# An adaLN transformer block on eight cores: a new order for the prologue

**Trace summary.** One profiled execution on the slowest core, in us unless ns is written; L12 is line 12 of the kernel. 1 busy time (PEld: TensorE's weight loads), 2 busy tenths in 40 slices (PEclk: granted clock), 3 DMA queues, 4 the chain that ended last, 5 costly groups with the idle time before them and its releaser, 6 DMA issues.

```text
span 4374.4 us, 63426 instructions; the slowest of 8 cores (4367.6 to 4374.4 us)
## 1 busy us (share of the span) xinstructions
PE 4160.8 (95%) x23536; PEld 2139.2 (49%) x23536; DVE 1754.1 (40%) x3294; ACT 923.5 (21%) x1008; POOL 244.1 (6%) x468
## 2 busy tenths in 40 slices
PE   0699999999998999899999999999999999999999
PEld 0466666666654444344444444444444444444444
DVE  6733333333323664145145145145145145135135
ACT  1344444554444443000000000000000000000000
POOL 1011111111100000000000000000000000000000
PEclk9899999999999999999999999999999999999999
DMA  9634444444316234648548548548648648637636
GB/s 208 149 49 62 45 64 66 62 59 57 40 39 144 89 115 88 115 141 228 89 138 230 95 137 222 103 135 215 112 127 220 116 118 224 120 109 224 128 97 212
DMA packets 152920, 545.50 MB, mean 125 GB/s; under 512 B 20784, under 2 KB 86576, under 8 KB 103728
## 3 DMA queue, kind: packets, MB, share of 16 engines
q0 software_dynamic: 66240, 184.58, 27.5%
q1 hardware_dynamic: 86384, 356.86, 26.9%
HBM read 574.65 MB, written 151.27 MB: 166 GB/s over the span
## 4 chain that ended last, share of the span: by engine, by line
PE 91%; DVE 3%; DMA 3%; issue 2%; ACT 1%; DVEq 0%; SPq 0%; ACTq 0%; POOLq 0%
PE PS L484 20%; PE PS L397 20%; PE PS L475 20%; PE PS L273 10%; PE PS L324 5%; PE PS L269 5%; PE PS L310 5%; PE PS L448 4%; DMA M<-wmod 1%; DVE M L763 1%; DMA M<-maskT 1%; PE PS L342 1%; DVE bnst L614 1%; ACT M L563 1%; DMA R<-x 0%
## 5 line engine op out<-in xcount | busy, mean ns | idle before, releaser
L484 PE MATMUL PS<-R 128*128 128x512 bf16 x4096 | 927.3, 379 | 14.2 <-DVE M L727 14.2
L475 PE MATMUL PS<-R 128*128 128x512 bf16 x4096 | 926.6, 379 | 2.6 <-DMA R<-wgu 2.6
L397 PE MATMUL PS<-M,R 128*128 128x512 bf16 x4096 | 894.3, 379 | 1.8 <-DVE R L732 1.8
L727 DVE TENSOR_TENSOR M<-PS,M 128x512 bf16<-128x512 f32 x256 | 177.1, 692 | 1441.9 <-PE PS L484 1402.2
L563 ACT ACTIVATE M<-PS,gtmp 128x1024 bf16<-128x1024 f32 x512 | 567.7, 1114 | 547.4 <-PE PS L310 547.4
L582 ACT ACTIVATE M<-PS 128x512 bf16<-128x512 f32 x256 | 152.7, 597 | 2464.7 <-PE PS L475 2443.8
L484 PEld LDWEIGHTS PS<-R 128*128 128x128 bf16 x4096 | 400.9, 98 | 499.0 <-issue 16.6
L475 PEld LDWEIGHTS PS<-R 128*128 128x128 bf16 x4096 | 400.8, 98 | 486.7 <-issue 5.5
L397 PEld LDWEIGHTS PS<-M,R 128*128 128x128 bf16 x4096 | 400.8, 98 | 485.2 <-issue 2.3
L273 PE MATMUL PS<-R,M 128*128 128x512 bf16 x2048 | 482.9, 380 | 0.0
L746 DVE TENSOR_TENSOR PS<-PS,M 128x512 f32<-128x512 f32 x512 | 358.1, 699 | 128.2 <-PE PS L397 126.1
(11 more groups left out here) (89 smaller groups left out, 1581.0 us busy)
## 6 DMA issues: line engine op xcount, KB each, us to landing
acc<-M SPq DMA_DIRECT2D x91, 1024.0 KB, 5.4
M<-acc SPq DMA_DIRECT2D x85, 1024.0 KB, 8.6
R<-wgu POOLq DMA_DIRECT2D x64, 1024.0 KB, 11.3
R<-acc SPq DMA_DIRECT2D x43, 1024.0 KB, 8.6
acc<-R SPq DMA_DIRECT2D x37, 1024.0 KB, 5.4
M<-wmod POOLq DMA_DIRECT2D x256, 128.0 KB, 3.6
M<-maskT SPq DMA_DIRECT2D x256, 128.0 KB, 5.1
M<-wd POOLq DMA_DIRECT2D x64, 512.0 KB, 16.6
```

What stands on the lines that cost most here:

```text
L397: mm = e.matmul(bank(4 + k % 4), hid[:, b, i * 128:(i + 1) * 128], wd[b][:, n * 512:(n + 1) * 512], start=(b == 0), stop=(b == GRP - 1))
L475: mm = e.matmul(bank(2 * (r % 2)), gu[b % 3][:, 0, dc, :], h2T[:, dc, strip * 512:(strip + 1) * 512], start=(dc == 0), stop=(dc == 15))
L484: mm = e.matmul(bank(2 * (r % 2) + 1), gu[b % 3][:, 1, dc, :], h2T[:, dc, strip * 512:(strip + 1) * 512], start=(dc == 0), stop=(dc == 15))
L727: e.tensor_mul(um[r % 2], bank(2 * (r % 2) + 1), mrep[r % 8]).then_inc(s_um, 1)
```

**Timings so far.**

| | us |
|---|---|
| median of the runs | 4390.94 |
| lowest | 4375.06 |
| profiled execution, its own time | 4376.05 |
| its span, slowest core | 4374.4 |
| spans of the eight cores | 4367.6 to 4374.4 |

**Task.**

```python
mod = (silu(c) @ wmod).reshape(8, 6, 1, 2048)      # c [8, 2048], wmod [2048, 6*2048]
sa, ca, ga, sb, cb, gb = (mod[:, j] for j in range(6))
ga, gb = (sign(g) * max(abs(g), 0.25) for g in (ga, gb))
h = layernorm(x) * (1 + ca) + sa                   # x [8, 2048, 2048] f32
x = x + ga * attention(h, w_qkv, w_out)            # 16 heads of 128
h = layernorm(x) * (1 + cb) + sb
x = x + gb * ffn(h)                                # 8192 wide; a router masks 64 blocks of 128, top 16
```

**Modification.** The 4096 columns of the modulation weights that the first layernorm needs come as an input of their own, laid out so that TensorE can take 128 x 128 blocks of them as weights: it sums them against silu(c) as a single moving column, 32 matmuls for each dc, and DVE copies the results out of PSUM. x has twelve buffers, and twelve tiles are loaded at the start. From the seventh of the 16 steps on, TensorE turns strips 0 to 2 column by column behind the sums, through two PSUM banks, and adds each column of strip 0 to its six fills, which stand in four banks of their own. Strips 1 and 2 are filled next, then strip 3 is turned and filled. ACT, not DVE, evicts the prologue's fills. wv and the first two wqk tiles are loaded after the twelfth weight tile. The replicated silu(c), needed by the attention stage's own modulation sums, is made after the last fill. The diff, cut (declarations, the alternation of small buffers and some changes of index are left out):

```diff
+def first_dcs(step):
+    return range((step - 6) * 8 // 5, (step - 5) * 8 // 5) if step >= 6 else ()
...
-    wmod_h = nc.dram_tensor("wmod", [6 * D, D], F32, kind="ExternalInput").ap()
+    wmp_h = nc.dram_tensor("wmod_first", [2 * D, D], F32, kind="ExternalInput").ap()
+    wmod_h = nc.dram_tensor("wmod", [4 * D, D], F32, kind="ExternalInput").ap()
...
-    hT = R1.rearrange("p (c t) -> p c t", c=16)
+    hT = R1.rearrange("p (s c t) -> p s c t", s=4, c=16)
...
+    x_a += [R1[:, 24576 + 4096 * j:28672 + 4096 * j].bitcast(F32) for j in range(2)]
+    x_a += [mf(59520, 2048), mf(67712, 2048)]
...
-    wm_p = [mb(4096 + 4096 * j, 2048) for j in range(8)]
-    c_rep = x_a[7]
+    wm_p = [mb(4096 + 4096 * j, 2048).rearrange("p (c j) -> p c j", c=16) for j in range(8)]
+    c_rep = x_a[4]
+    c_rows = parts[0:32, 0:128]
...
     def pe_x_tr(e, t, strip, dc):
-        if t >= 4:
-            e.wait_ge(s_ta if t % 2 == 0 else s_td, (t - 4) // 2 + 1)
+        bk = t % 4 if t >= 48 else t % 2
+        if t in (50, 51):
+            e.wait_ge(s_ue, 4)
+        elif t >= 2:
+            back = t - 4 if t >= 52 else t - 2
+            e.wait_ge(s_ta if t % 2 == 0 else s_td, back // 2 + 1)
         for k in range(4):
             i = 4 * strip + k
             if dc == 0:
                 e.wait_ge(s_xh, i + 1)
-            mm = e.matmul(bank(t % 4)[:, k * 128:(k + 1) * 128], x_a[i % 8][:, dc * 128:(dc + 1) * 128],
+            mm = e.matmul(bank(bk)[:, k * 128:(k + 1) * 128], x_a[i % 12][:, dc * 128:(dc + 1) * 128],
                           identf, start=(k == 0), stop=(k == 3), is_transpose=True)
         mm.then_inc(s_t, 1)
+    def pe_mod(e, dc):
+        if dc >= 2:
+            e.wait_ge(s_ca1, dc - 1)
+        for half in range(2):
+            m = 2 * dc + half
+            e.wait_ge(s_wmp[m % 8], 16 * (m // 8 + 1))
+            for kc in range(16):
+                mm = e.matmul(bank(6 + dc % 2)[:, half:half + 1], wm_p[m % 8][:, kc, :], silu_col[:, kc:kc + 1],
+                              start=(half == 0 and kc == 0), stop=(kc == 15), skip_group_check=True)
+        mm.then_inc(s_mod, 1)
+    def pe_first_fills(e, dc):
+        if dc == 0:
+            e.wait_ge(s_wv[0], 16)
+            e.wait_ge(s_wqk[0], 16)
+            e.wait_ge(s_wqk[1], 16)
+        e.wait_ge(s_ta if dc % 2 == 0 else s_td, 3 * dc // 2 + 1)
+        for k in range(4):
+            mm = e.matmul(bank(2 + k // 2)[:, (k % 2) * 256:(k % 2) * 256 + 256],
+                          hT[:, 0, dc, k * 128:(k + 1) * 128], wv[0][:, dc, :],
+                          start=(dc == 0 and k % 2 == 0), stop=(dc == 15), skip_group_check=True)
+            if dc == 15:
+                mm.then_inc(s_u, 1)
+        for k in range(2):
+            mm = e.matmul(bank(4 + k), wqk[k][:, dc, :], hT[:, 0, dc, :], start=(dc == 0), stop=(dc == 15))
+            if dc == 15:
+                mm.then_inc(s_u, 1)
...
     def pe(e):
         e.wait_ge(s_con, 4)
-        t = 0
-        for dc in range(NDC):
-            for strip in range(2):
-                pe_x_tr(e, t, strip, dc)
-                t += 1
-        u = 0
-        for strip in range(4):
-            if strip >= 2:
+        e.wait_ge(s_cc, 32)
+        e.matmul(bank(0)[:, 0:32], c_rows, identf[0:32, 0:32], start=True, stop=True, is_transpose=True
+                 ).then_inc(s_ct, 1)
+        e.wait_ge(s_silu, 1)
+        for step in range(NDC):
+            pe_mod(e, step)
+            for dc in first_dcs(step):
+                for strip in range(3):
+                    pe_x_tr(e, 3 * dc + strip, strip, dc)
+                if dc:
+                    pe_first_fills(e, dc - 1)
+        pe_first_fills(e, 15)
+        e.wait_ge(s_ca1, 16)
+        u = 6
+        for strip in range(1, 4):
+            if strip == 3:
                 for dc in range(NDC):
-                    pe_x_tr(e, t, strip, dc)
-                    t += 1
-            done = (32, 32, 48, 64)[strip]
-            e.wait_ge(s_ta, done // 2)
-            e.wait_ge(s_td, done // 2)
+                    pe_x_tr(e, 48 + dc, 3, dc)
+            e.wait_ge(s_ta, 32 if strip == 3 else 24)
+            e.wait_ge(s_td, 32 if strip == 3 else 24)
             for k in range(4):
                 pe_fill(e, u + k, "v", 0, 4 * strip + k, 0, 16)
             pe_fill(e, u + 4, "q", 0, strip, 0, 16)
             pe_fill(e, u + 5, "k", 0, strip, 0, 16)
             u += 6
+        e.wait_ge(s_ue, 24)
...
     def act_xhat(e, i):
-        act_root(e, i, s_var, s_rt)
+        if i in (0, 12):
+            act_root(e, i, s_var, s_rt)
+        if i not in (11, 15):
+            act_root(e, i + 1, s_var, s_rt)
         e.wait_ge(s_ln, i + 1)
-        e.activation(x_a[i % 8], x_a[i % 8], AF.Identity, scale=rstd[:, i:i + 1], bias=nmr[:, i:i + 1]
+        e.activation(x_a[i % 12], x_a[i % 12], AF.Identity, scale=rstd[:, i:i + 1], bias=nmr[:, i:i + 1]
                      ).then_inc(s_xh, 1)
     def act_x_ev(e, t, strip, dc):
         e.wait_ge(s_t, t + 1)
         e.wait_ge(s_ca1, dc + 1)
-        e.activation(hT[:, dc, strip * 512:(strip + 1) * 512], bank(t % 4), AF.Identity,
+        e.activation(hT[:, strip, dc, :], bank(t % 4 if t >= 48 else t % 2), AF.Identity,
                      scale=ca1[:, dc:dc + 1], bias=modv[:, dc:dc + 1]).then_inc(s_ta, 1)
+    def act_fill_ev(e, strip, j):
+        u = 6 * strip + j
+        e.wait_ge(s_u, u + 1 if strip else (2, 2, 4, 4, 5, 6)[j])
+        if strip:
+            src = bank(6 + u % 2)
+        else:
+            src = bank((2, 2, 3, 3, 4, 5)[j])[:, 256 * (j % 2) if j < 4 else 0:]
+        if j < 4:
+            e.activation(vv[0][:, 4 * strip + j, :, 0:128], src[:, 0:256].rearrange("p (a c) -> p a c", a=2),
+                         AF.Copy).then_inc(s_ue, 1)
+        else:
+            dst = (qT if j == 4 else kT)[0]
+            e.activation(dst[:, strip * 512:(strip + 1) * 512], src, AF.Copy).then_inc(s_ue, 1)
...
     def act(e):
+        e.wait_ge(s_ct, 1)
+        e.activation(silu_col, bank(0)[:, 0:16], AF.Silu).then_inc(s_silu, 1)
+        for i in range(12):
+            act_xhat(e, i)
+        for t in range(0, 48, 2):
+            act_x_ev(e, t, t % 3, t // 3)
+        for j in range(6):
+            act_fill_ev(e, 0, j)
+        for j in range(4):
+            act_fill_ev(e, 1, j)
+        act_xhat(e, 12)
+        act_fill_ev(e, 1, 4)
+        act_xhat(e, 13)
+        act_fill_ev(e, 1, 5)
+        act_fill_ev(e, 2, 0)
+        act_fill_ev(e, 2, 1)
+        act_xhat(e, 14)
+        act_fill_ev(e, 2, 2)
+        act_fill_ev(e, 2, 3)
+        act_xhat(e, 15)
+        act_fill_ev(e, 2, 4)
+        act_fill_ev(e, 2, 5)
+        for dc in range(0, 16, 2):
+            act_x_ev(e, 48 + dc, 3, dc)
+        for j in range(6):
+            act_fill_ev(e, 3, j)
         e.wait_ge(s_c, 16)
         e.activation(silu_rep, c_rep, AF.Silu).then_inc(s_silu, 1)
-        for i in range(8):
-            act_xhat(e, i)
-        for dc in range(NDC):
-            act_x_ev(e, 2 * dc, 0, dc)
-        for i in range(8, 12):
-            act_xhat(e, i)
-        for dc in range(0, 8, 2):
-            act_x_ev(e, 32 + dc, 2, dc)
-        act_xhat(e, 12)
-        for dc in range(8, 16, 2):
-            act_x_ev(e, 32 + dc, 2, dc)
-        for i in range(13, 16):
-            act_xhat(e, i)
-        for dc in range(0, 16, 2):
-            act_x_ev(e, 48 + dc, 3, dc)
...
     def dve(e):
         c = Chain(e, s_dv)
         e.memset(gtmp[:, 31:32], EXP_BIAS).then_inc(s_con, 1)
-        e.wait_ge(s_silu, 1)
-        t = 0
-        for m in range(32):
-            dc, half = divmod(m, 2)
-            if m % 3 == 0 and m // 3 < 8:
-                dve_stat(e, c, m // 3)
-            if m % 3 == 1 and m // 3 < 8:
-                dve_rstd(e, c, m // 3, s_var, s_rt, s_ln)
-            e.wait_ge(s_wmp[m % 8], 16 * (m // 8 + 1))
-            e.scalar_tensor_tensor(wm_p[m % 8], wm_p[m % 8], 1.0, silu_rep, OP.mult, OP.mult,
-                                   accum_out=modv[:, 16 * half + dc:16 * half + dc + 1]).then_inc(s_mod, 1)
-            if half == 1:
-                e.wait_ge(s_mod, m + 1)
-                e.tensor_scalar(ca1[:, dc:dc + 1], modv[:, 16 + dc:17 + dc], 1.0, None, OP.add
-                                ).then_inc(s_ca1, 1)
-                if dc >= 11:
-                    dve_x_ev(e, 2 * (dc - 11) + 1, 1, dc - 11)
-        for dc in range(5, NDC):
-            dve_x_ev(e, 2 * dc + 1, 1, dc)
+        for step in range(NDC):
+            for i in (2 * step, 2 * step + 1) if step < 6 else ():
+                dve_stat(e, c, i)
+                if i:
+                    dve_rstd(e, c, i - 1, s_var, s_rt, s_ln)
+            if step == 5:
+                dve_rstd(e, c, 11, s_var, s_rt, s_ln)
+            src = bank(6 + step % 2)
+            e.wait_ge(s_mod, step + 1)
+            c.step(e.tensor_copy(modv[:, step:step + 1], src[:, 0:1]))
```

(111 more changed lines are left out.)

**Effect.** The kernel now needs 0.6% less time.

| | before | after |
|---|---|---|
| median of 20 runs each, us | 4398.85 | 4373.49 |
| lowest, us | 4373.94 | 4348.04 |
| ratio after / before | | 0.994 (95% interval 0.9913 to 0.9967) |
| profiled execution, its own time, us | 4376.05 | 4375.92 |
| spans of its eight cores, us | 4367.6 to 4374.4 | 4336.4 to 4374.4 |

What follows compares the result with a forecast made beforehand. It took full DMA to bound the prologue up to the last sum and TensorE the rest: 156 + 61 + 4 = 221 us to the first score against 251, 30 us off. It predicted 4,352 us, range 4,328 to 4,385.

Steps and rivals of the forecast that it cites:

- What bounds the prologue: Up to about 145 us: DVE's 72.8 us of sums run beside full DMA, so their own length is not saved.
- When the last sum comes: End of the loads: weights, wv and wqk 111 us, x tiles 42 us, start 3 us; data there at 156 us.
- What is left behind the last sum: Last sum to first score: two columns, strips 1 and 2, strip 3's transposes, fills and evictions; 61 us.
- The late Silu: Before the first exponential: the Silu made late, with two table loads, costs about 4 us.
- The feared slow side: Last ten steps: TensorE at lower clock needs about 14 us each instead of 7; end at 4,425 us.
- the promised 30: Before the first attention score: 221 us against 251, so 30 us off; the TensorE-bound rest of the kernel stays.

**Why the prediction was right in its mechanism and size, and where steps missed.**

**What bounds the prologue.** The prediction said that DVE's sums ran beside DMA that was full, so that taking 72.8 us of work from DVE would not by itself be saved. That held. In the kernel before with only the sums moved to TensorE, the last sum came at 141 to 144 us instead of 144 to 145, and the first attention score at 251 to 254 us on six cores, and later on two with a lower clock, instead of 250 to 252. Nothing was gained. The Trainium skill, DMA: Bandwidth & Descriptors, section Specifications, gives about 358 GB/s as the HBM limit of a core. The trace agrees: the casting loads here write 169 GB/s of bf16 from f32 of twice the size, so an estimate of what they read is 338 GB/s, under that limit, with the DMA share at 1.05.

**When the last sum comes.** The prediction added the bytes of weights, wv, wqk and twelve x tiles at the rates of the trace before and got 156 us for the data of the last sum. With all transposes put behind the sums, so that TensorE has nothing else to do, the last sum waited for its weights until 157.0 us on core 0. The size is right, but partly by luck: the sum took 9.4 MB of x and c and 2.8 MB of casting loads for the first 50 us, where the queues of core 5 show 8.64 MB and 3.58 MB. By its own method, 3.58 MB at 170 GB/s leave 26 us for the 8.64 MB, so x would go at some 330 GB/s and the data would be there at 152 us. What the prediction missed is that TensorE's chain ends at the same time as the loads: with 20 of the 32 weight tiles not loaded at all, some 60 us of DMA time less, the last sum still came at 140 to 144 us. The prediction named only DMA as what sets it; it was DMA up to the first column at 100 us, with short waits up to 121 us, and from then on the chain of transposes, evictions and fills. In the kernel after DVE read the last sum at 159.4 us in the mean, 15 us later than before, where the prediction had 11.

**What is left behind the last sum.** The prediction had 61 us in place of some 106: two columns, two strips of fills, strip 3. Measured in the mean of the cores: 62.9 us, in place of 106.9. This is the main cause of the outcome: the transposes of strips 0 to 2 and strip 0's fills lie beside the loads, which takes 44 us off, and the last sum comes 15 us later, which leaves 29. With the same kernel and this overlap alone taken out, the first score came at 263.2 us in the mean instead of 222.2, later than the 251.0 of the kernel before, and the time was 1.0012 (0.9986 to 1.0037) of that before.

**The late Silu.** The replicated silu(c) made after the last fill, with a table load before it and one before the first exponential, was put at 4 us. ACT's timeline on core 7 shows its parts:

```profile
219.04 0.60 ACT L584 ACTIVATE M<-PS 128x512 bf16<-128x512 f32 x1 [2.86 <-PE PS L283]
219.66 1.28 ACT L638 ACT_TABLE_LOAD   x1
220.95 1.91 ACT L638 ACTIVATE M<-R 128x2048 bf16<-128x2048 f32 x1
222.88 1.28 ACT L645 ACT_TABLE_LOAD   x1
224.17 2.12 ACT L645 ACTIVATE M<-PS,gtmp 128x1024 bf16<-128x1024 f32 x2
```

The two loads and the Silu add up to 4.5 us, of which 1.3 were there before, and TensorE works on fills in part of it: its wait for the exponential grew from 0.5 to 2.5 us, so the cost was 2 us, not 4. The Trainium skill, ScalarE: Activation LUTs, section What ACT_TABLE_LOAD costs, has 1283 ns for the load and about 1380 ns more for a drain at every switch to a different set. The load agrees; of the drain nothing is seen here, since the load starts 0.02 us behind the last eviction (219.04 + 0.60) and the Silu 0.01 us behind the load. The measurement decides: 1.29 us from the start of the load to the start of the Silu.

**The feared slow side.** TensorE at a lower clock, with 14 us for each of the last ten steps, did not come: its granted clock from 100 to 150 us was 0.93 to 1.00 over the cores instead of the 0.76 to 0.80 of before, and on core 5 from 127 us on steps with one column took 3.9 us, with two 6.9 us.

**The sum and the number.** The sum put the first score at 156 + 61 = 217 us and took 4 us more for the Silu: 34 us less 4. Measured in the mean of the cores, the first score came at 222.2 us instead of 251.0, 29 us earlier, and the Silu took 2 of them: 27 us for the promised 30. The last sum was 3 us later than summed and what stands behind it 2 us longer, and the Silu 2 us cheaper. The ratio 0.994 (0.9913 to 0.9967) makes 26 us (14 to 38) of it for the kernel. The stated 4,352 us lies 2 us under 4353.76, the median of the thirteen executions that the ratio takes, and 9 us under their mean; the range of 4,328 to 4,385 holds both. To come so near is partly luck. The prediction doesn't say from what time it takes the 30 us, its number is 39 us under the 4390.94 that was known as the median of before and 24 under the profiled execution of 4376.05, and whole times of either kernel differ by some 20 us. In the profiled execution after, that difference sits in two cores whose granted clock fell to 0.81 between 525 and 625 us.

**What the prediction did not see.** It took TensorE's sums as a thing that saves nothing, which is true only in the old order. With the new order kept and the sums back on DVE, the last sum came at 181 to 185 us and the first score at 244.2 us in the mean: only 7 of the 29 us were left. DVE must both sum and evict there, in order, and a step with two columns took 9.0 us against 6.9. A part of the loss is TensorE's clock: where it was granted 0.70 instead of 1.00, such a step took 11.1 us. That part, 3 or 4 us by an estimate from three such steps, was not separated by a run. So neither part carries the gain by itself: the sums on TensorE free the engine that the overlap needs for its evictions.

**What to carry to other kernels.**

When a stage is bound by loads, look for work behind the stage that needs only the data already there, and ask which engine it would take; making the stage's own arithmetic cheaper gained nothing here until that work moved in. An engine with two duties in order is not priced by adding its busy times: while DVE summed for 4.6 us, TensorE stood before full PSUM banks. Price the chain of the helper work as well as the load it hides under; here both ended within 3 us, and 60 us less of loading bought only 18.

**What the runs showed of the hardware.**

- Matmuls of one column with a new 128 x 128 weight block each follow one another every 25 to 30 ns: 32 of them took 0.94 us, although the rows give 100 ns for a weight load and 164 ns for a matmul. These durations overlap and can't be added.
- TensorE's granted clock rose during transposes alone: in the kernel before, on core 5, 76 f32 transposes ran in a row from 144.92 to 155.95 us, with 0.50 granted from 145 to 149 us and 1.00 from 151 us on.
- Granted clock after the prologue varies from core to core in one execution: 693 matmuls in a full window of 100 us at 0.81, and 835 at 1.00, with the same program. The two cores at 0.81 ended 27 and 30 us behind the mean of the other six, as much as the whole change.
- x tiles and casting weight tiles together are written at 218 to 230 GB/s, casting tiles alone at 169, both with the DMA share near 1: counted as bytes read from HBM, twice the 169 as an estimate, the casting loads are not slow.
